# Reciprocal square roots moved from one GpSimd power instruction to ten VectorE instructions, in a two-slot hybrid network kernel

## The chip, the cores and the metric

The kernel runs on one core of one Trainium2 chip. The metric is the device time of one launch in microseconds (us). The engines are TensorE (PE, with its weight loads shown apart as PEld), VectorE (DVE), ScalarE (ACT), GpSimd (POOL) and SyncE (SP, which issues the DMAs). Each runs its own instruction stream in order, and they meet at semaphores only.

## What is computed

The reference is a two-layer network over token blocks. Its chain of residual steps, and the two places that the change is about, are these:

```python
x = x + _L0_attn_a_ref(_layernorm(x), ...)   # two-way state-space block
x = x + _L0_ffn_ref(_layernorm(x), ...)      # eight experts, a norm inside each
x = x + _L0_attn_b_ref(_layernorm(x), ...)   # linear attention
x = x + _L0_ffn_ref(_layernorm(x), ...)      # the same experts again
x = x + _L1_attn_a_ref(_layernorm(x), ...)   # retention, with a norm per head (group norm)
x = x + _L1_ffn_ref(_layernorm(x), ...)      # attention, then eight wider experts
x = x + _L1_attn_b_ref(_layernorm(x), ...)   # latent attention
x = x + _L1_ffn_ref(_layernorm(x), ...)      # attention and wider experts again

# inside _L0_ffn_ref: every expert's hidden row is normalised
h = _ln(jnp.einsum('td,edh->teh', xf, w1) + b1, ln1_g, ln1_b)   # (x - mu) * rsqrt(var + 1e-5) * g + b

# inside _L1_attn_a_ref: every head's output is normalised
out = (out - mean) * jax.lax.rsqrt(var + EPS)
```

So a reciprocal root is needed for each token and expert (512 tokens by 8 experts, held as 128 partitions by 32 values) and for each token and head (512 by 16, held as 128 by 64).

## The kernel before

The input is eight blocks of 512 tokens by 128 features. Two blocks are in flight at a time, one in each of two **slots** (s = 0 and 1) that have their own arena in SBUF and their own four PSUM banks; names in the rows below leave the slot number out. The list `steps` (function `schedule`) is the network as a row of named steps; `head` is its part up to and with the retention, `tail` the rest. The program first runs the head alone in slot 1 ("enter"), then three times a loop body in which slot 0 does the whole network for one block while slot 1 does the tail for its block and then the head for the next one ("pair"), and last one such body without the new head ("last"). Function `interleave` merges the two slots' steps into one order by lengths written out by hand (`LENGTH`), in sections: a step's function on an engine is a generator, and each `yield` in it ends a section. The same merged order rules on all engines. So an engine that waits for one slot's data holds back the other slot's work behind it.

The steps that matter here:

- `moe0_in` (the experts' entry, twice in each head). VectorE works out the router and each expert's variance (lines 875 and 878, eight times each), adds the constants (880, 881) and raises `expert_var`. GpSimd takes the variances to the power -0.5 in one instruction (889) and raises `expert_root`. VectorE then splits the roots into three bf16 parts (`split3`, lines 502 to 511), TensorE turns them (860), ScalarE copies them out (898), and the experts' matrix products (905, 909) follow.
- `ret_out` (the end of the retention, once in each head). VectorE makes mean and variance per head (1311 to 1317) and raises `var`; GpSimd takes the power (1328) and raises `rstd`; VectorE scales, applies the norm's weight and bias and the gate (1320 to 1323), and the step `project` goes on with TensorE (1013, 1019) and the residual add (1033).
- The layer norms (`norm_stats`, `norm_pool`, `norm_apply`, lines 419 to 439) have a power of their own on GpSimd, of 128 by 4 values (439). The change leaves it as it is.
- The wider experts of the second layer, `moe1`: TensorE's second product (1579) fills a PSUM bank that VectorE adds into the sum (1600); the next second product waits until that add has emptied the bank.
- `attend`: attention, in which TensorE (1404, 1431, 1440) and ScalarE (1472) work in turn and VectorE has little to do (1456, 1457).
- `c.link(ins)`: the instruction raises a semaphore of its own engine when done, and the engine waits for it before it goes on. A row of linked instructions runs strictly one after the other.
- `leave`: at the end of each body the SP queue clears every semaphore of the two slots one by one (lines 402 and 403) before it lets the engines start the next one. The names come from the table `RAISES`: 127 clears before the change.

Of the kernel before, what the change touches and what calls it, by code (L numbers as in the profile page):

```python
# [11 lines left out]
BF16 = mybir.dt.bfloat16  # L12
ALU = mybir.AluOpType
# [3 lines left out]
P = 128  # L17
T = 512
NT = T // P
SLOTS = 2  # L20
H = 16
HD = P // H
HP = H // 2
E = 8
# [9 lines left out]
MASKED = -1.0e30  # L34

# [9 lines left out]
def layout(sections):  # L45
# [58 lines left out]
    "moe0_in": {"exped": 1, "weighed": 1, "expert_var": 1, "expert_root": 1, "root_parts": 1,  # L104
# [12 lines left out]
    "ret_out": {"var": 1, "rstd": 1, "context": 1, "bank2": 1, "bank3": 1},  # L117
# [173 lines left out]
def network(nc, x, wts, rows, consts, tables, out):  # L291
    steps = schedule()
    prog = Program(nc, steps)
    stack = ExitStack()
    with stack:
        def sb(name, shape, dt=FP32):
            return stack.enter_context(nc.sbuf_tensor(name, shape, dt))
# [27 lines left out]
        ce = sb("ce", [P, E])  # L325
# [3 lines left out]
        mhalf64 = sb("mhalf64", [P, NT * H])  # L329
        mhalf = mhalf64[:, 0:NT * E]  # L330
# [21 lines left out]
        var = lambda s: sm(s, 32, NT)  # L352
        rstd = lambda s: sm(s, 36, NT)
# [4 lines left out]
        def over_tokens(ap):  # L358

            return ap.unsqueeze(1).to_broadcast([P, NT, ap.shape[1]])  # L360
# [52 lines left out]
        v, a, g, pe = nc.vector, nc.scalar, nc.gpsimd, nc.tensor  # L413
# [27 lines left out]
        def turn(c, s, src, b, last_j=0, identity=None, reverse=False):  # L441

            for t in range(NT):
                at = (NT - 1 - t if reverse else t) * P
                last = pe.matmul(bank(s, b)[:, at:at + P], src[:, t, :], identity, is_transpose=True,  # L445
                                 start=True, stop=True)
            last.then_inc(c.fills(b), 1)

# [327 lines left out]
        rvar = lambda s: ar(s, RT + 104, NT * E)  # L776
# [63 lines left out]
        quad = lambda s: rrest(s)  # L840
# [24 lines left out]
        def moe0_in_v(c, s, arg):  # L865
# [15 lines left out]
            v.tensor_tensor(rvar(s).rearrange("p (t e) -> p t e", t=NT), quad(s), over_tokens(ce[:, :]), ALU.add).then_inc(c.raises("expert_var"), 1)  # L881
            yield
            v.wait_ge(c.sem("expert_root"), c.nth("expert_root"))
            split3(c, rroot(s), [rparts(s)[:, :, k, :] for k in range(3)], rrest(s)).then_inc(c.raises("root_parts"), 1)

        def moe0_in_p(c, s, arg):
            yield
            g.wait_ge(c.sem("expert_var"), c.nth("expert_var"))
            g.tensor_tensor(rroot(s).rearrange("p t e -> p (t e)"), rvar(s), mhalf[:, :], ALU.pow).then_inc(c.raises("expert_root"), 1)
# [414 lines left out]
        def ret_out_v(c, s, arg):  # L1304
# [19 lines left out]

        def ret_out_p(c, s, arg):
            yield
            g.wait_ge(c.sem("var"), c.nth("var"))
            g.tensor_tensor(ar(s, NMP, NT * H), ar(s, NM, NT * H), mhalf64[:, :], ALU.pow).then_inc(c.raises("rstd"), 1)
# [341 lines left out]
        POOL.update({"moe0_in": moe0_in_p, "moe0_out": moe0_out_p})  # L1670
# [4 lines left out]
        POOL.update({"stack": stack_p, "ret_out": ret_out_p})  # L1675
# [68 lines left out]
        @block.gpsimd  # L1744
        def _(pool):
            pool.memset(mhalf64[:, :], -0.5).then_inc(setup["mhalf_ready"], 1)
# [224 lines left out]
```

## Time and profile before

| what | us |
|---|---|
| median of 3 runs (lowest to highest) | 7229.8 (7221.32 to 7236.04) |
| the profiled execution, its own time | 7239.51 |
| its span, first to last instruction | 7237.7 |
| PE busy in the span | 5268.5 (73%) |
| DVE busy | 3986.9 (55%) |
| ACT busy | 2556.9 (35%) |
| POOL busy | 954.5 (13%) |

The mean granted clock of TensorE over the span was 0.798 of full speed. In the chain of work that ended last, followed back from the last instruction, PE has 47% of the span, DVE 25%, ACT 11% and POOL 3%; 9% is time in which the profile shows no cause. No engine is busy all the time: the time is set by two latency chains, one for each slot, that share in-order engines. So what an instruction is worth depends on the place in which it stands: where another engine's work of the other slot goes on meanwhile, its duration costs nothing, and where all engines wait for it, it costs all of it. The timelines below show which is the case for each place.

### The profile page before, as it was taken

How to read it: one execution, taken by the hardware profiler on the slowest of the kernel's cores; microseconds unless marked ns; L12 is line 12 of the kernel's file. 1: busy time of each engine (PE TensorE's matmuls, PEld its weight loads, DVE VectorE, ACT ScalarE, POOL GpSimd, SP SyncE). 2: the span in 40 equal slices, each digit the busy share in tenths (PEclk: the TensorE clock that was granted, in tenths of full speed). 3: DMA queues.
4: the chain of work that ended last, by engine and by line, in shares of the span. 5: the costliest groups of instructions: out<-in, count | busy, mean ns of one | idle time of the engine just before them, and what ended most of it. 6: DMA issues, size and time to landing. Idle time of an engine off the chain costs nothing.

```text
span 7237.7 us, 62015 instructions
## 1 busy us (share of the span) xinstructions
PE 5268.5 (73%) x22636; PEld 2406.7 (33%) x22636; DVE 3986.9 (55%) x7760; ACT 2556.9 (35%) x3394; POOL 954.5 (13%) x437
## 2 busy tenths in 40 slices
PE   4655777777876777777776678777787767777857
PEld 2232243233324233334232324323323423432423
DVE  5656665527654765534763575562666375654133
ACT  2322523254342442245324243324433434233413
POOL 2202200003101220001200121010220022000000
PEclk8776887788878797788778789768877868777968
DMA  1000001000001000100000000020000000010010
GB/s 69 0 16 15 0 17 30 15 4 16 14 1 28 6 0 17 30 14 3 17 14 17 17 1 17 1 43 4 8 10 14 17 17 0 17 30 15 2 30 2
DMA packets 54782, 106.77 MB, mean 15 GB/s; under 512 B 8128, under 2 KB 43712, under 8 KB 47936
## 3 DMA queue, kind: packets, MB, share of 16 engines
q1 hardware_dynamic: 54464, 102.66, 6.5%
q8 instruction: 184, 3.01, 0.2%
q14 instruction: 134, 1.10, 0.1%
HBM read 74.18 MB, written 28.44 MB: 14 GB/s over the span
## 4 chain that ended last, share of the span: by engine, by line
PE 47%; DVE 25%; ACT 11%; issue 9%; DMA 4%; POOL 3%; SPq 1%; DVEq 0%; POOLq 0%; ACTq 0%; PEldq 0%
PE bank L1431 6%; PE bank L1579 6%; PE bank L1569 6%; PE bank L1343 5%; DVE arena L1356 5%; ACT arena L1472 4%; PE bank L669 4%; PE bank L1404 3%; PE bank L909 3%; DVE arena L702 3%; PE bank L919 2%; DVE arena L697 1%; POOL arena L708 1%; PE bank L445 1%; ACT L1472 1%
## 5 line engine op out<-in xcount | busy, mean ns | idle before, releaser
L1472 ACT ACTIVATE arena<-bank 128x1024 f32<-128x1024 f32 (+3 forms) x768 | 704.7, 918 | 741.0 <-PE bank L1404 481.2
L1356 DVE TENSOR_REDUCE arena<-bank 128x1 f32<-128x512 f32 (+3 forms) x1536 | 850.5, 613 | 193.8 <-PE bank L1343 126.8
L1343 PE MATMUL bank<-arena 48*128 48x512 bf16 (+3 forms) x1536 | 674.2, 507 | 273.9 <-DVE arena L1356 180.8
L708 POOL TENSOR_TENSOR arena<-arena 128x1024 f32<-128x1024 f32 x256 | 603.6, 2358 | 1679.9 <-DVE arena L702 1667.4
L1431 PE MATMUL bank<-arena 128*9 128x512 f32 (+3 forms) x3072 | 770.8, 582 | 8.4 <-ACT arena L1472 8.4
L702 DVE TENSOR_TENSOR_SCAN arena<-arena 128x1024 f32<-128x1024 f32 x256 | 687.5, 2686 | 56.4 <-ACT arena L682 49.1
L669 PE MATMUL bank<-arena,consts 128*128 128x512 f32 x1024 | 598.7, 716 | 70.5 <-POOL arena L708 70.5
L439 POOL TENSOR_TENSOR small<-small,mhalf 128x4 f32<-128x4 f32 x120 | 122.1, 1018 | 3573.1 <-DVE small L424 3572.4
L1569 PE MATMUL bank<-arena,weights 128*128 128x512 f32 x1024 | 522.2, 638 | 77.9 <-ACT arena L1588 77.9
L1579 PE MATMUL bank<-weights,arena 128*128 128x128 f32 x4096 | 502.5, 282 | 34.1 <-DVE arena L1600 34.1
L1404 PE MATMUL bank<-arena 51*128 51x512 bf16 (+2 forms) x1536 | 303.4, 384 | 305.7 <-ACT arena L1472 239.1
L1579 PEld LDWEIGHTS bank<-weights,arena 128*128 128x128 f32 x4096 | 491.8, 198 | 94.0 <-issue 92.3
L1600 DVE SCALAR_TENSOR_TENSOR arena<-bank,arena 128x128 f32<-128x128 f32 x512 | 143.8, 343 | 598.7 <-PE bank L1579 598.7
L1588 ACT ACTIVATE arena<-bank,weights 128x512 f32<-128x512 f32 x512 | 345.5, 686 | 345.5 <-PE bank L1569 339.4
L1343 PEld LDWEIGHTS bank<-arena 48*128 48x128 bf16 x1536 | 138.3, 103 | 764.8 <-DVE arena L1356 449.3
L697 DVE TENSOR_TENSOR arena<-arena,bank 128x1024 f32<-128x1024 f32 x256 | 308.8, 1206 | 112.9 <-PE bank L657 112.6
L682 ACT ACTIVATE arena<-arena,weights 128x511 f32<-128x511 f32 x512 | 340.7, 714 | 77.3 <-DVE arena L702 53.6
L1404 PEld LDWEIGHTS bank<-arena 51*128 51x128 bf16 x1536 | 76.1, 94 | 811.0 <-ACT arena L1472 626.2
L941 DVE SCALAR_TENSOR_TENSOR arena<-bank,weights,arena 128x512 f32<-128x512 f32 x256 | 189.7, 749 | 251.5 <-PE bank L909 233.6
L669 PEld LDWEIGHTS bank<-arena,consts 128*128 128x128 f32 x1024 | 214.4, 223 | 320.6 <-issue 196.9
L688 ACT COPY arena<-bank 128x512 f32<-128x512 f32 x256 | 148.3, 579 | 460.1 <-PE bank L657 415.0
L445 PE MATMUL bank<-consts,W 128*128 128x128 f32 x256 | 65.8, 406 | 335.2 <-DVE W L429 330.5
(285 smaller groups left out, 6929.6 us busy)
## 6 DMA issues: line engine op xcount, KB each, us to landing
parts<-arena SPq DMA_DIRECT2D x128, 192.0 KB, 3.1
arena<-parts SPq DMA_DIRECT2D x128, 192.0 KB
arena<-parts SPq DMA_DIRECT2D x128, 128.0 KB
weights<-in_wts SPq DMA_DIRECT2D x1, 9213.0 KB, 27.8
arena<-in_tables SPq DMA_DIRECT2D x32, 256.0 KB, 2.9
arena<-parts SPq DMA_DIRECT2D x128, 64.0 KB
X<-in_x SPq DMA_DIRECT2D x8, 256.0 KB, 3.3
out<-X SPq DMA_DIRECT2D x8, 256.0 KB, 2.3
```

Source lines behind the costliest of these rows:

```text
L669: last = pe.matmul(bank(s, 2 + h)[:, :], I, BX(s, n)[:, h, :], start=n == 0, stop=n == NS - 1)
L697: v.tensor_tensor(BX(s, n), halves(ar(s, DX, 1024)), bank(s, 0)[:, :].unsqueeze(1).to_broadcast([P, 2, T]), ALU.mult).then_inc(c.drains(0), 1)
L702: v.tensor_tensor_scan(flat, ar(s, RING + 1024 * (n % 2), 1024), flat, 0.0, ALU.mult, ALU.add).then_inc(c.raises("state"), 1)
L708: g.tensor_tensor(BX(s, n), BX(s, n), CB(s, n).unsqueeze(1).to_broadcast([P, 2, T]), ALU.mult).then_inc(c.raises("state_c"), 1)
L1343: last = pe.matmul(bank(s, qt)[:, 0:n], stacks(s, QS)[r, h // 2, qt * P:(qt + 1) * P], stacks(s, KS)[r, h // 2, 0:n], start=True, stop=not ...
L1356: v.tensor_reduce(minus_max(s)[:, qt, h:h + 1], bank(s, qt)[:, 0:n], AXX, ALU.max, negate=True).then_inc(c.drains(qt), 1)
L1404: last = pe.matmul(bank(s, par)[:, 0:T - q0], stacks(s, KS)[r, a2, kt * P:(kt + 1) * P], stacks(s, QS)[r, a2, q0:T], start=True, stop=not ...
L1431: last = pe.matmul(bank(s, b)[at:at + HD + 1, q0:T], vaug(s)[:, kt, 2 * a2 + par, :], pair_probs(s, kt, T - q0)[:, par, :], start=kt == 0, ...
L1472: a.activation(pair_probs(s, kt, n), both_banks(s, 0, n), ACT.Exp, scale=SCORE_SCALE).then_inc(c.drains(1), 1)
L1569: pe.matmul(bank(s, j % 2)[:, :], w("We1", e * H1 + j * P, P), ar(s, OT1, T), start=True, stop=True).then_inc(c.fills(j % 2), 1)
L1579: last = pe.matmul(bank(s, 2)[:, t * P:(t + 1) * P], h1(s, e, j)[:, t * P:(t + 1) * P], w("We2", (e * 4 + j) * P, P), start=j == 0, stop=j ...
L1588: a.activation(h1(s, e, j), bank(s, j % 2)[:, :], ACT.Gelu, bias=w("be1", e * 4 + j, 1)).then_inc(c.drains(j % 2), 1)
```

## The change

The two powers on GpSimd go (`moe0_in_p` and `ret_out_p` are deleted, with the semaphores `expert_var` and `expert_root`; `ret_out` no longer raises `var` and `rstd`, which the layer norms still use). In their place VectorE calls a new function, which takes half of the value's bits away from a constant to get a first guess and improves it by three Newton steps: ten linked instructions. For the experts they stand right behind line 881, in the same section; for the retention they stand in the next section, just ahead of the scaling. The tile of constants -0.5 shrinks from 64 columns to 4.

```diff
+ROOT_GUESS = float(0x5F3759DF)
...
+        def root_vector(c, root, x, scratch):
+
+            c.link(v.tensor_scalar(root.bitcast(I32), x.bitcast(I32), -0.5, ROOT_GUESS, ALU.mult, ALU.add))
+            for _ in range(3):
+                c.link(v.scalar_tensor_tensor(scratch, x, -0.5, root, ALU.mult, ALU.mult))
+                c.link(v.tensor_tensor(scratch, scratch, root, ALU.mult))
+                c.link(v.scalar_tensor_tensor(root, scratch, 1.5, root, ALU.add, ALU.mult))
...
-            v.tensor_tensor(rvar(s).rearrange("p (t e) -> p t e", t=NT), quad(s), over_tokens(ce[:, :]), ALU.add).then_inc(c.raises("expert_var"), 1)
-            yield
-            v.wait_ge(c.sem("expert_root"), c.nth("expert_root"))
+            c.link(v.tensor_tensor(rvar(s).rearrange("p (t e) -> p t e", t=NT), quad(s), over_tokens(ce[:, :]), ALU.add))
+            root_vector(c, rroot(s).rearrange("p t e -> p (t e)"), rvar(s), rrest(s).rearrange("p t e -> p (t e)"))
+            yield
             split3(c, rroot(s), [rparts(s)[:, :, k, :] for k in range(3)], rrest(s)).then_inc(c.raises("root_parts"), 1)
...
-            v.tensor_scalar(mean, mean, 1.0 / HD, 1e-5, ALU.mult, ALU.add).then_inc(c.raises("var"), 1)
-            yield
-            v.wait_ge(c.sem("rstd"), c.nth("rstd"))
+            c.link(v.tensor_scalar(mean, mean, 1.0 / HD, 1e-5, ALU.mult, ALU.add))
+            yield
+            root_vector(c, ar(s, NMP, NT * H), mean, ar(s, NMR, NT * H))
             c.link(v.tensor_tensor(groups(o), groups(o), wide(ar(s, NMP, NT * H)), ALU.mult))
```

**First place:** VectorE in the loop body, where slot 1 ends its retention (arena1, lines 1316 to 1323) while slot 0 adds up its last wider experts (arena0, line 1600). Before:

```order
L1316 TENSOR_REDUCE arena1<-arena1 128x64
L1317 TENSOR_SCALAR arena1<-arena1 128x64
L1600 SCALAR_TENSOR_TENSOR arena0<-bank01,arena0 128x128 x4
L1320 TENSOR_TENSOR arena1<-arena1 128x512
L1322 TENSOR_TENSOR arena1<-arena1,rows 128x512 x2
L1323 TENSOR_TENSOR arena1<-arena1 128x512
L1600 SCALAR_TENSOR_TENSOR arena0<-bank01,arena0 128x128 x8
```

The same place with the change; its lines 1320, 1321, 1599, 1324, 1326 and 1327 are the lines 1316, 1317, 1600, 1320, 1322 and 1323 of before, and 452 to 456 are the new function, whose last three rows come three times:

```order
L1320 TENSOR_REDUCE arena1<-arena1 128x64
L1321 TENSOR_SCALAR arena1<-arena1 128x64
L1599 SCALAR_TENSOR_TENSOR arena0<-bank01,arena0 128x128 x4
L452 TENSOR_SCALAR arena1<-arena1 128x64
L454 SCALAR_TENSOR_TENSOR arena1<-arena1 128x64
L455 TENSOR_TENSOR arena1<-arena1 128x64
L456 SCALAR_TENSOR_TENSOR arena1<-arena1 128x64
...
L1324 TENSOR_TENSOR arena1<-arena1 128x512
L1326 TENSOR_TENSOR arena1<-arena1,rows 128x512 x2
L1327 TENSOR_TENSOR arena1<-arena1 128x512
L1599 SCALAR_TENSOR_TENSOR arena0<-bank01,arena0 128x128 x8
```

The ten instructions stand between the first add of slot 0 and the scaling, where VectorE waited for GpSimd; nothing else has moved.

**Second place:** VectorE where slot 0 enters its first experts (arena0) while slot 1 ends a step and begins the layer norm of the next (small1, X1, W1). Before:

```order
L974 TENSOR_TENSOR X1<-X1,arena1 128x512
L880 TENSOR_TENSOR arena0<-arena0 128x32
L881 TENSOR_TENSOR arena0<-arena0,ce 128x32
L419 BN_STATS small1<-X1 128x6 x4
L422 BN_AGGR small1<-small1 128x2 x4
L424 TENSOR_SCALAR small1<-small1 128x4
L429 TENSOR_SCALAR W1<-X1,small1 128x128 x4
L502 CAST arena0<-arena0 128x4x8
```

With the change (lines 978, 889, 890, 420, 423, 425, 430 and 511 are the rows above):

```order
L978 TENSOR_TENSOR X1<-X1,arena1 128x512
L889 TENSOR_TENSOR arena0<-arena0 128x32
L890 TENSOR_TENSOR arena0<-arena0,ce 128x32
L452 TENSOR_SCALAR arena0<-arena0 128x32
L454 SCALAR_TENSOR_TENSOR arena0<-arena0 128x32
L455 TENSOR_TENSOR arena0<-arena0 128x32
L456 SCALAR_TENSOR_TENSOR arena0<-arena0 128x32
...
L420 BN_STATS small1<-X1 128x6 x4
L423 BN_AGGR small1<-small1 128x2 x4
L425 TENSOR_SCALAR small1<-small1 128x4
L430 TENSOR_SCALAR W1<-X1,small1 128x128 x4
L511 CAST arena0<-arena0 128x4x8
```

The ten instructions now stand ahead of slot 1's layer norm, which they did not have to pass before.

**Third place:** GpSimd around the place at which slot 1 runs its second experts and ends its retention, before:

```order
L439 TENSOR_TENSOR small1<-small1,mhalf64 128x4 x3
L889 TENSOR_TENSOR arena1<-arena1,mhalf64 128x32
L439 TENSOR_TENSOR small1<-small1,mhalf64 128x4 x2
L439 TENSOR_TENSOR small0<-small0,mhalf64 128x4
L1114 MEMSET arena1 128x2048
L1328 TENSOR_TENSOR arena1<-arena1,mhalf64 128x64
L439 TENSOR_TENSOR small0<-small0,mhalf64 128x4
```

and with the change (line 440 is line 439 of before, 1118 is 1114):

```order
L440 TENSOR_TENSOR small1<-small1,mhalf 128x4 x5
L440 TENSOR_TENSOR small0<-small0,mhalf 128x4
L1118 MEMSET arena1 128x2048
L440 TENSOR_TENSOR small0<-small0,mhalf 128x4
L1749 REGISTER_ALU
```

The two large powers are gone, and the small ones of the layer norms no longer queue behind them.

## Rows read from the trace of the kernel before

**Rows 1.** The page: the span, and the chain by engine.

```profile
span 7237.7 us, 62015 instructions
...
PE 47%; DVE 25%; ACT 11%; issue 9%; DMA 4%; POOL 3%; SPq 1%; DVEq 0%; POOLq 0%; ACTq 0%; PEldq 0%
```

**Rows 2.** Groups of POOL by form: count, busy us, mean ns, idle before and releaser.

```profile
L889 POOL TENSOR_TENSOR arena<-arena,mhalf 128x32 f32<-128x32 f32 x16 | 86.8, 5428 | 367.4 <-DVE arena L881 367.4
L1328 POOL TENSOR_TENSOR arena<-arena,mhalf 128x64 f32<-128x64 f32 x8 | 84.4, 10547 | 617.2 <-DVE arena L1317 617.2
```

**Rows 3.** Groups of DVE by form.

```profile
L1228 DVE SCALAR_TENSOR_TENSOR arena<-arena,consts 128x128 f32<-128x128 f32 x16 | 5.6, 352 | 0.6
L510 DVE TENSOR_TENSOR arena<-arena 128x64 f32<-128x64 f32 x24 | 5.4, 225 | 0.8
L510 DVE TENSOR_TENSOR arena<-arena 128x128 f32<-128x128 f32 x16 | 4.7, 293 | 0.6
L510 DVE TENSOR_TENSOR arena<-arena 128x32 f32<-128x32 f32 x16 | 3.1, 192 | 0.6
L502 DVE CAST arena<-arena 128x32 bf16<-128x32 f32 x16 | 2.8, 175 | 33.2 <-POOL arena L889 33.2
```

**Rows 4.** Timeline, head alone in slot 1: start, us, engine, line [idle before].

```profile
341.10 0.18 DVE L502 CAST arena<-arena 128x32 bf16<-128x32 f32 x1 [5.54 <-POOL arena L889]
...
561.28 0.69 DVE L1320 TENSOR_TENSOR arena<-arena 128x512 f32<-128x512 f32 x1 [10.66 <-POOL arena L1328]
```

**Rows 5.** Timeline where slot 0 enters its first experts.

```profile
976.97 0.86 DVE L419 BATCH_NORM_STATS2 small<-X 128x6 f32<-128x128 f32 x4
...
978.28 0.17 DVE L424 TENSOR_SCALAR small<-small 128x4 f32<-128x4 f32 x1
982.52 1.01 POOL L439 TENSOR_TENSOR small<-small,mhalf 128x4 f32<-128x4 f32 x1
983.56 1.11 DVE L429 TENSOR_SCALAR W<-X,small 128x128 f32<-128x128 f32 x4 [5.12 <-POOL small L439]
...
984.73 1.11 PE L445 MATMUL bank<-consts,W 128*128 128x128 f32 x4 [14.22 <-DVE W L429]
984.74 1.80 POOL L1114 MEMSET arena<- 128x2048 f32 x1 [1.21 <-DVE W L429]
...
985.03 1.55 DVE L509 CAST arena<-arena 128x32 bf16<-128x32 f32 x1
```

**Rows 6.** Timeline of PE, slot 0: after the second experts' roots, and after the retention.

```profile
1137.52 0.09 PEld L860 LDWEIGHTS bank<-identb,arena 128*24 128x24 bf16 x1 [0.23 <-issue]
...
1327.32 0.42 PEld L1013 LDWEIGHTS bank<-consts,arena 128*128 128x128 f32 x4 [0.86 <-issue]
```

**Rows 7.** Timeline of DVE, slot 1: what follows L881 at its first and second experts.

```profile
1932.05 0.26 DVE L1456 RECIPROCAL arena<-bank 128x16 f32<-128x16 f32 x1 [9.68 <-PE bank L1440]
...
2095.64 0.26 DVE L1456 RECIPROCAL arena<-bank 128x16 f32<-128x16 f32 x1 [26.84 <-PE bank L1440]
```

**Rows 8.** Timeline, slot 1 ends its retention beside slot 0's wider experts.

```profile
2284.49 1.13 DVE L1600 SCALAR_TENSOR_TENSOR arena<-bank,arena 128x128 f32<-128x128 f32 x4 [0.25 <-PE bank L1579]
...
2287.98 3.73 PE L1579 MATMUL bank<-weights,arena 128*128 128x128 f32 x32
...
2294.91 0.69 DVE L1320 TENSOR_TENSOR arena<-arena 128x512 f32<-128x512 f32 x1 [9.28 <-POOL arena L1328]
...
2297.69 1.12 DVE L1600 SCALAR_TENSOR_TENSOR arena<-bank,arena 128x128 f32<-128x128 f32 x4
...
2298.96 5.55 PE L1579 MATMUL bank<-weights,arena 128*128 128x128 f32 x32 [7.25 <-DVE arena L1600]
```

**Rows 9.** Stretch of that place: PE, PEld, DVE, ACT, POOL busy, then granted clock.

```profile
2291.70:2295.00 3.30, 0.01 (x1) 0.00 (x0) 0.10 (x1) 0.00 (x0) 3.17 (x1) 1.00 0.00 0
```

**Rows 10.** Chain of waits at a body's end: start, us, what (two clears of 127).

```profile
2315.38 0.03 SPq L402
...
2315.43 0.03 SPq L402
```

More of the change, by code:

```diff
@@ L12 @@
 BF16 = mybir.dt.bfloat16
+I32 = mybir.dt.int32
 ALU = mybir.AluOpType
@@ L103 @@
     "combine": {"mixed": 1, "bank0": 1, "bank1": 1, "bank2": 1},
-    "moe0_in": {"exped": 1, "weighed": 1, "expert_var": 1, "expert_root": 1, "root_parts": 1,
+    "moe0_in": {"exped": 1, "weighed": 1, "root_parts": 1,
                 "bank0": 2, "bank1": NT, "bank2": NT, "bank3": 1},
@@ L116 @@
     "ret_pair": {"retained": 1, "bank0": 1, "bank1": 1},
-    "ret_out": {"var": 1, "rstd": 1, "context": 1, "bank2": 1, "bank3": 1},
+    "ret_out": {"context": 1, "bank2": 1, "bank3": 1},
     "attn_in": {"q_parts": 1, "k_parts": 1, "bank0": 1, "bank1": 1, "bank2": 1},
@@ L328, in network @@
         half_bg = sb("half_bg", [P, 1])
-        mhalf64 = sb("mhalf64", [P, NT * H])
-        mhalf = mhalf64[:, 0:NT * E]
+        mhalf = sb("mhalf", [P, NT])
         ARENA = 11968
@@ L880, in moe0_in_v @@
             c.link(v.tensor_tensor(quad(s), quad(s), rroot(s), ALU.add))
-            v.tensor_tensor(rvar(s).rearrange("p (t e) -> p t e", t=NT), quad(s), over_tokens(ce[:, :]), ALU.add).then_inc(c.raises("expert_var"), 1)
+            c.link(v.tensor_tensor(rvar(s).rearrange("p (t e) -> p t e", t=NT), quad(s), over_tokens(ce[:, :]), ALU.add))
+            root_vector(c, rroot(s).rearrange("p t e -> p (t e)"), rvar(s), rrest(s).rearrange("p t e -> p (t e)"))
             yield
-            v.wait_ge(c.sem("expert_root"), c.nth("expert_root"))
             split3(c, rroot(s), [rparts(s)[:, :, k, :] for k in range(3)], rrest(s)).then_inc(c.raises("root_parts"), 1)
-        def moe0_in_p(c, s, arg):
-            yield
-            g.wait_ge(c.sem("expert_var"), c.nth("expert_var"))
-            g.tensor_tensor(rroot(s).rearrange("p t e -> p (t e)"), rvar(s), mhalf[:, :], ALU.pow).then_inc(c.raises("expert_root"), 1)
         def moe0_in_s(c, s, arg):
@@ L1323, in ret_out_v @@
             v.tensor_tensor(o, o, ar(s, CT, T), ALU.mult).then_inc(c.raises("context"), 1)
-        def ret_out_p(c, s, arg):
-            yield
-            g.wait_ge(c.sem("var"), c.nth("var"))
-            g.tensor_tensor(ar(s, NMP, NT * H), ar(s, NM, NT * H), mhalf64[:, :], ALU.pow).then_inc(c.raises("rstd"), 1)
         def query_tiles(causal, kt):
@@ L1669, in network @@
         VECTOR.update({"moe0_in": moe0_in_v, "moe0": moe0_v, "moe0_first": moe0_v, "moe0_out": moe0_out_v})
-        POOL.update({"moe0_in": moe0_in_p, "moe0_out": moe0_out_p})
+        POOL.update({"moe0_out": moe0_out_p})
         TENSOR.update({"moe0_in": moe0_in_t, "moe0": moe0_t, "moe0_first": moe0_t, "moe0_out": moe0_out_t})
@@ L1674, in network @@
                        "ret_pair": ret_pair_v, "ret_out": ret_out_v})
-        POOL.update({"stack": stack_p, "ret_out": ret_out_p})
+        POOL.update({"stack": stack_p})
         TENSOR.update({"project": project_t, "linear": linear_t, "ret_in": ret_in_t, "ret_pair_first": ret_pair_t,
@@ L1745, in _ @@
         def _(pool):
-            pool.memset(mhalf64[:, :], -0.5).then_inc(setup["mhalf_ready"], 1)
+            pool.memset(mhalf[:, :], -0.5).then_inc(setup["mhalf_ready"], 1)
             pool.wait_ge(setup["mhalf_ready"], 1)
```

## The prediction

> **What bounds the kernel now.** I read the page first, for the span and the chain that ended last; then the groups of GpSimd and VectorE instructions; then the timeline at each kind of place where a large power runs; and last the granted clock at the one place where TensorE stops for it. The span is 7237.7 us, and PE has only 47% of the chain, DVE 25%, with POOL at 3% [rows 1]. So no engine is the bound, and an instruction counts where every engine waits for it. The two large powers take 5.43 us (16 of them) and 10.55 us (8 of them), 171 us together [rows 2]. The reader should not take that for the stake: most of it lies beside other work. The 24 powers fall into seven kinds of place, and the timeline tells for each who waits.
>
> 1. The head alone in slot 1, once. Nothing else runs; VectorE sits idle 5.54 us for each of two expert powers and 10.66 us for the retention's [rows 4], and all engines wait behind it.
> 2. Slot 0's first experts, four times. VectorE doesn't wait for the large power itself: it goes on with slot 1's layer norm. But the small power of that norm queues behind the large one on GpSimd: its input is ready at 978.28 + 0.17 = 978.45, it starts at 982.52, and VectorE idles 5.12 us until 983.56. TensorE has then been idle for 14.22 us [rows 5].
> 3. Slot 0's second experts, four times. VectorE idles 5.54 us here too (six such waits make the 33.2 us of [rows 3], two of them the head's), but TensorE works at the other slot's attention, and when it comes to the first product that needs the roots, its row names no wait, only "issue" [rows 6].
> 4. Slot 0's retention, four times. The same: the projection's first weight load shows "issue" [rows 6].
> 5. and 6. Slot 1's first and second experts, three times each. VectorE's next instruction waits for TensorE anyway, 9.68 and 26.84 us [rows 7].
> 7. Slot 1's retention beside slot 0's last wider experts, three times. VectorE idles 9.28 us; slot 0's add (line 1600) stands behind the wait, so the second product (line 1579) that needs its bank emptied starts only at 2298.96, after 7.25 us in which TensorE does nothing, and then takes 5.55 us where the same 32 products took 3.73 just before [rows 8].
>
> **The change, part by part.** *The price of ten instructions.* At the experts they are 128 by 32, at the retention 128 by 64. A two-input VectorE instruction from SBUF takes 192 ns at 32 and 225 ns at 64 columns; linked as these are, 0.04 us and 0.03 us of idle time come before each (0.6 us over 16, 0.8 over 24) [rows 3]. That makes 10 x 0.23 = 2.3 us for the experts and 10 x 0.26 = 2.6 us for the retention. Two forms have no row at this width. The six instructions with a scalar and two tensors I bound by 352 against 293 ns at 128 columns [rows 3], 0.06 us each more, 0.36 us a train; from below they can't be cheaper than the plain ones by anything that shows (the cheapest row of this width is 175 ns [rows 3]). I take the plain price, since the dearer row reads its scalar from a column and these have it in the instruction. The guess, on integers, lies between 0.18 us and the slowest cast of its width, 1.55 us [rows 5]; I take 0.19, because the 1.55 ran beside a GpSimd fill and none stands beside a train. At the far ends a train is 0.36 + 1.36 = 1.7 us longer.
>
> *The two powers removed* take 5.43 and 10.55 us [rows 2], 28 and 47 times a VectorE instruction of the same size. The Trainium skill ("GPSIMD Engine Reference", section 3.1 Elementwise) has GpSimd at about half of VectorE's rate for two-input elementwise work. Put against the ten instructions as an estimate, that rule would make the power some 0.4 us and the change a loss of about 2 us at each of the seven exposed places of kinds 1 and 2, 13 us in all. The trace doesn't bear it out for a power: the row decides, so it gets no chance below.
>
> *Kind 1:* the ten stand where the wait was. 2 x (5.54 - 2.3) + (10.66 - 2.6) = 6.5 + 8.1 = 14.6 us.
>
> *Kind 2:* here the change moves work to a busier place: the ten stand ahead of slot 1's layer norm on VectorE, and the normalisation, its turning on TensorE and the next step wait behind them. The norm's statistics end 2.3 us later, at 980.75; the small power then finds GpSimd free, takes 1.01 us, and with 0.1 us for two hand-overs VectorE goes on at 981.86 instead of 983.56. So 1.7 us are won, four times: 6.8 us. All engines are waiting there, so it moves all.
>
> *Kinds 3 to 6:* nothing. The cover is slot 1's or slot 0's attention on TensorE and ScalarE. If that cover were gone, kind 3 would give 4 x 3.2 = 13 us more; the rows say that it isn't. The added VectorE time meets idle time of 9.68 and 26.84 us at kinds 5 and 6 [rows 7] and costs nothing; at kinds 3 and 4 the train is shorter than the wait that it replaces.
>
> *Kind 7:* slot 0's first add ends at 2284.49 + 1.13 = 2285.62; with the train the scaling starts at 2288.2 instead of 2294.91. From the scaling to the next add it takes 2297.69 - 2294.91 = 2.78 us, so VectorE is there at 2291.0. What is late next is TensorE: its product ends at 2287.98 + 3.73 = 2291.71 [rows 8]. The add starts at 2291.75, 5.9 us earlier, with 0.7 us in hand for a dearer train. The clock comes on top: TensorE's idle time falls from 7.25 to about 1.3 us, and through the first 3.3 us of today's gap the granted clock is still 1.00, 2.4 GHz [rows 9]. So the next product should take 3.73, not 5.55 us: 1.8 more. 3 x 7.77 = 23.3 us.
>
> *The rest:* two names less in two slots are four semaphore clears less of 127, 0.05 us each [rows 10], at four body ends: 0.8 us. The smaller fill of -0.5 is done while the weights load: nothing.
>
> Sum: 14.6 + 6.8 + 23.3 + 0.8 = 45.5 us. The profiled execution took 7239.51 us, 9.7 more than the median of the runs, 7229.8, and would come to 7194.0; I take the saving off the median: 7184.3, so **7184**.
>
> **The rivals.**
>
> *The clock falls all the same at kind 7* (the shorter gap lands badly, or the clock is granted by more than this gap). For it: today it does fall there. Against it: it holds for 3.3 us of idle time first [rows 9]. Only the 1.8 us go, three times: saving 40.0, time 7190.
>
> *The guess is held up by GpSimd.* The cast beside the fill took 1.55 instead of 0.18 us [rows 5]. If the same met the train at the seven places of kinds 1 and 2: 7 x 1.37 = 9.6 us less saved, time 7194. Against it: the order has no GpSimd instruction beside a train at these places. The Trainium skill ("Advanced Engine Details and Errata", VectorE Performance Modes, Mode Summary) says that GpSimd shares VectorE's second SBUF port, and that two-port Vector instructions and GpSimd ones block each other; a single-input instruction such as the guess would be of that sort. The trace agrees for the fill, not for the power: the layer norm's small instructions ran undisturbed beside it.
>
> *Kind 7 is hidden after all:* something besides the bank holds the product of line 1579, and the wait turns into another. Against it: its inputs are from a step before, and the row names the add. Saving 22.2, time 7208.
>
> *Slower: the train costs what it replaces.* Each instruction waits for the one before to have written, and if such an instruction on these forms takes p us, ten take T = 10p. Beyond T = 3.3 us kind 7 loses too; the saving is then 2 x (5.54 - T) + (10.66 - T) + 4 x (4.0 - T) + 3 x (9.3 - T) + 0.8 = 66.4 - 10T (4.0 is what a free GpSimd alone would give at kind 2: 983.56 - 978.45 - 1.11), and up to 5.5 us of clock. It is nothing at p = 0.66 and 24 us of loss at p = 0.9: 7253. For it: a cast of this width took 1.55 us. Against it: all undisturbed rows of this width are between 175 and 192 ns, a third of that. That the change doesn't do what it says, because the train is as long as the power at kind 1 (p = 0.55), is the same rival further down: 66.4 - 55 + 5.5 = 17 us saved, 7213.
>
> **How the numbers follow.** Chances: the forecast 0.78; the clock rival 0.07; the held guess 0.03; kind 7 hidden 0.05; a dear train 0.07, of it 0.04 about no change and 0.03 a loss. About 0.2%, 14.5 us, is what a measurement of this kernel can tell from no change. The first four are faster by more: 0.93; same 0.04; slower 0.03. The forecast's own range: the far ends of the unknown prices cost 7 x 1.7 at kinds 1 and 2 and 3 x 1.0 at kind 7, 15 us, which leaves 30 saved, 7200; below, nothing is cheaper than the rows, and the 7 us by which the runs of before lie about their median give 7177. For what the clock elsewhere may do with shifted work I go to 7172, and to 7203 above, which takes in the first two rivals: **7172 to 7203**.
>
> **What would show it.** In the profile of the changed kernel: GpSimd without the two groups; ten new VectorE rows of about 0.19 us (experts) and 0.22 us (retention); about 2.3 us between line 881's successor and the split in the head alone; at kind 2 VectorE's idle time ahead of the normalisation down from 5.12 to about 1.1 us; at kind 7 TensorE's wait for the add down from 7.25 to 1.3 us and the next 32 products at 3.7 us. VectorE's busy time grows by about 16 x 1.9 + 8 x 2.2 = 48 us without lengthening anything. I am wrong if the new rows are above 0.3 us, if TensorE waits longer at kinds 3 to 6 than before, or if the span shrinks by less than 30 us although the three waits went as said.

## The result and the profile after

The changed kernel takes 7186.4 us (median of 14 runs, 7170.2 to 7202.2) beside 7233.9 us for the kernel before on the same chip (14 runs, 7204.9 to 7245.3). The ratio is 0.9939, with a 95% interval of 0.9930 to 0.9947. That is 38 to 51 us saved, and the medians differ by 47.6. The forecast was 45.5 saved and 7184 in all.

In the fences of timelines below, the columns are the start in us, the duration, the engine, the line, the operation with its tiles, and in brackets the idle time of the engine before it and what ended it. The first fence is from the page of the changed kernel: the span, the engines' busy time, and the chain that ended last, by engine. It answers to [rows 1].

```profile
span 7177.4 us, 62225 instructions
...
PE 5241.3 (73%) x22636; PEld 2393.2 (33%) x22636; DVE 4036.7 (56%) x8000; ACT 2555.1 (36%) x3394; POOL 782.8 (11%) x413
...
PE 45%; DVE 25%; issue 12%; ACT 11%; DMA 4%; POOL 3%; SPq 1%; DVEq 0%; POOLq 0%; ACTq 0%; PEldq 0%
```

GpSimd has lost 171.7 us (954.5 before), VectorE has gained 49.8 (3986.9 before), and the chain has the same shares of DVE and POOL as before. So the shares of the whole would not have told a reader that 45 us were to be had.

The groups of GpSimd in the changed kernel (count, busy us, mean ns, idle before and its releaser). The two groups of [rows 2] are gone, and what is left is the scan's, the small power of the layer norms and the fill:

```profile
L717 POOL TENSOR_TENSOR arena<-arena 128x1024 f32<-128x1024 f32 x256 | 603.1, 2356 | 1682.6 <-DVE arena L711 1674.5 <-ACT arena L697 8.1
L440 POOL TENSOR_TENSOR small<-small,mhalf 128x4 f32<-128x4 f32 x120 | 122.0, 1017 | 4665.2 <-DVE small L425 4664.5
L1118 POOL MEMSET arena<- 128x2048 f32 x32 | 57.7, 1805 | 40.3 <-DVE W L430 40.3
```

The new groups of VectorE by form, with the same columns. They answer to the rows 192 and 225 ns of [rows 3]:

```profile
L454 DVE SCALAR_TENSOR_TENSOR arena<-arena 128x32 f32<-128x32 f32 x48 | 9.2, 192 | 1.6
L455 DVE TENSOR_TENSOR arena<-arena 128x32 f32<-128x32 f32 x48 | 9.2, 192 | 1.6
L454 DVE SCALAR_TENSOR_TENSOR arena<-arena 128x64 f32<-128x64 f32 x24 | 5.4, 225 | 0.8
L452 DVE TENSOR_SCALAR arena<-arena 128x32 int32<-128x32 int32 x16 | 2.9, 182 | 0.5
L452 DVE TENSOR_SCALAR arena<-arena 128x64 int32<-128x64 int32 x8 | 1.5, 191 | 0.2
```

The two forms that had no row before cost what was taken for them: an instruction with a scalar and two tensors is no dearer than a plain two-input one (192 and 192 ns), and the guess on integers takes 182 and 191 ns.

**The head alone** (the first of its two experts, and its retention), which answers to [rows 4]:

```profile
338.51 0.19 DVE L890 TENSOR_TENSOR arena<-arena,ce 128x32 f32<-128x32 f32 x1
...
340.98 0.18 DVE L511 CAST arena<-arena 128x32 bf16<-128x32 f32 x1
...
548.54 0.20 DVE L1321 TENSOR_SCALAR arena<-arena 128x64 f32<-128x64 f32 x1
...
551.33 0.69 DVE L1324 TENSOR_TENSOR arena<-arena 128x512 f32<-128x512 f32 x1
```

From the variances to the split it is 340.98 - 338.51 = 2.47 us, where it was 5.73; from the variances to the scaling 2.79, where it was 10.86.

**Slot 0's first experts**, which answers to [rows 5]:

```profile
966.17 0.19 DVE L890 TENSOR_TENSOR arena<-arena,ce 128x32 f32<-128x32 f32 x1
...
969.97 0.17 DVE L425 TENSOR_SCALAR small<-small 128x4 f32<-128x4 f32 x1
970.22 1.01 POOL L440 TENSOR_TENSOR small<-small,mhalf 128x4 f32<-128x4 f32 x1 [7.51 <-DVE small L425]
971.26 1.11 DVE L430 TENSOR_SCALAR W<-X,small 128x128 f32<-128x128 f32 x4 [1.12 <-POOL small L440]
...
972.43 1.80 POOL L1118 MEMSET arena<- 128x2048 f32 x1 [1.21 <-DVE W L430]
...
972.72 1.55 DVE L518 CAST arena<-arena 128x32 bf16<-128x32 f32 x1
```

The small power starts 0.25 us after its input instead of 4.2, and VectorE idles 1.12 us instead of 5.12. From the variances (966.17) to the normalisation (971.26) it is 5.09 us, where it was 6.70.

**Slot 1's retention beside slot 0's wider experts**, which answers to [rows 8]:

```profile
2268.74 1.13 DVE L1599 SCALAR_TENSOR_TENSOR arena<-bank,arena 128x128 f32<-128x128 f32 x4 [0.31 <-PE bank L1578]
...
2269.78 0.18 DVE L452 TENSOR_SCALAR arena<-arena 128x64 int32<-128x64 int32 x1
...
2272.16 3.73 PE L1578 MATMUL bank<-weights,arena 128*128 128x128 f32 x32
2272.34 0.69 DVE L1324 TENSOR_TENSOR arena<-arena 128x512 f32<-128x512 f32 x1
...
2275.93 1.13 DVE L1599 SCALAR_TENSOR_TENSOR arena<-bank,arena 128x128 f32<-128x128 f32 x4 [0.73 <-PE bank L1578]
...
2277.21 3.81 PE L1578 MATMUL bank<-weights,arena 128*128 128x128 f32 x32 [1.31 <-DVE arena L1599]
```

From the first add to the second product it is 2277.21 - 2268.74 = 8.47 us, where it was 2298.96 - 2284.49 = 14.47. TensorE's idle time fell from 7.25 to 1.31 us, and the 32 products behind it from 5.55 to 3.81. The add now waits 0.73 us for TensorE's product, which is the 0.7 us in hand that the prediction had.

### The profile page after: what moved, and what is told of

The parts are those of the page before. It is cut to its first block, busy times and chain, and to the rows that moved or that the text cites. A ratio compares the mean times of both kernels' runs of the same rounds, so it can differ in the third digit from the quotient of the medians.

```text
span 7177.4 us, 62225 instructions
## 1 busy us (share of the span) xinstructions
PE 5241.3 (73%) x22636; PEld 2393.2 (33%) x22636; DVE 4036.7 (56%) x8000; ACT 2555.1 (36%) x3394; POOL 782.8 (11%) x413
## 3 DMA queue, kind: packets, MB, share of 16 engines
q14 instruction: 137, 1.12, 0.1%
## 4 chain that ended last, share of the span: by engine, by line
PE 45%; DVE 25%; issue 12%; ACT 11%; DMA 4%; POOL 3%; SPq 1%; DVEq 0%; POOLq 0%; ACTq 0%; PEldq 0%
PE bank L1430 6%; DVE arena L1355 5%; PE bank L1578 5%; PE bank L1342 5%; PE bank L1568 4%; ACT arena L1471 4%; PE bank L678 4%; PE bank L1403 3%; PE bank L913 3%; DVE arena L711 3%; PE bank L923 2%; DVE arena L706 1%; POOL arena L717 1%; ACT L1471 1%; DMA parts<-arena 1%
## 5 line engine op out<-in xcount | busy, mean ns | idle before, releaser
L1568 PEld LDWEIGHTS bank<-arena,weights 128*128 128x128 f32 x1024 | 184.9, 200 | 362.3 <-ACT arena L1587 243.6
```

Source lines behind the costliest of these rows:

```text
L1568: pe.matmul(bank(s, j % 2)[:, :], w("We1", e * H1 + j * P, P), ar(s, OT1, T), start=True, stop=True).then_inc(c.fills(j % 2), 1)
```

## The experiments

The theory is the prediction's: only three kinds of place are open (the head alone; slot 0's first experts; slot 1's retention beside the wider experts), each by what its timeline shows, and all other places are covered. The rivals differ by run. The lengths of places below are differences of starts in the timelines, as in the three readings above; a place has the same length at each of its repeats in one run to within some hundredths, with one exception that is named where it comes. The runs' times are medians, each beside the kernel before on the same chip.

### Experts alone, retention alone

Both are the kernel before with a train of ten only where a condition says so; elsewhere GpSimd keeps its power. The semaphores stay.

```diff
+        def by_vector(c, s, what):
+            return what == "experts"          # the other run: what == "retention"
...
+            if by_vector(c, s, "experts"):
+                v.wait_ge(c.sem("expert_var"), c.nth("expert_var"))
+                root_vector(c, rroot(s).rearrange("p t e -> p (t e)"), rvar(s), rrest(s).rearrange("p t e -> p (t e)")).then_inc(c.raises("expert_root"), 1)
...
+            if by_vector(c, s, "experts"):
+                return
```

> The ten VectorE instructions at the experts' roots only; the retention's root stays a GpSimd power, and all semaphores stay. Theory (only the places count at which every engine waits): the head alone gives 2 x 3.3 us and slot 0's first experts 4 x 1.6 us, the other ten expert roots nothing: 13 us saved, ratio to the kernel before 0.998. Rival A (the removed GpSimd time counts, 16 x 5.43 of 171 us, so half of the whole saving): 24 us saved, 0.9967. Rival B (a saving at slot 0's second experts too, where VectorE stops waiting 5.5 us): 13 + 4 x 3.3 = 26 us, 0.9964.

> The ten VectorE instructions at the retention's root only; the experts' roots stay GpSimd powers. Theory: the head alone gives 8.1 us, slot 1's retention beside slot 0's last wider experts 3 x 7.7 us, slot 0's retention nothing: 31 us saved, ratio 0.9957, with TensorE's wait there at 1.3 us and the next 32 products at 3.8 us. Rival A (half of the saving, as the removed GpSimd time is half): 24 us, 0.9967. Rival B (slot 0's retention gives its 8 us too): 31 + 4 x 8.1 = 64 us, 0.9912.

Measured: the experts alone 7210.7 us, ratio 0.9969 (0.9958 to 0.9981); the retention alone 7205.0, ratio 0.9960 (0.9947 to 0.9973). The two savings, 22 and 29 us by the ratios, make 51 together, by their intervals as much as the whole change's 38 to 51. The retention came out as the theory had it (TensorE's wait at slot 1's retention is 1.31 us there and the 32 products behind it take 3.81), and its rival of 64 us is outside the interval; its rival of 24 us is inside and is not excluded by this time. The time of the experts alone doesn't separate: its interval is 14 to 30 us, the theory's 13 is at its edge, and both rivals (24 and 26) are well inside. The rows do separate: the two places in the head alone are 3.26 us shorter, the four of slot 0's first experts 1.74 us each, together 13.5 us, and at slot 0's second experts the first product that needs the roots comes 8.46 us after the variances, as before. So by its rows the change there is what the theory says, and the time holds some 9 us more that stand at none of these places (below). The next pair of runs settles it against these rivals: there the covered places, slot 0's second experts among them, have the train by themselves.

### The open places alone, the covered places alone

The same edit with the condition by place; the numbers are the prediction's kinds.

```diff
+        def by_vector(c, s, what):
+            return place(c, s, what) in (1, 2, 7)      # the other run: in (3, 4, 5, 6)
```

> The ten VectorE instructions at ten of the 24 places only: the head alone, slot 0's first experts, slot 1's retention (the places called open). The fourteen others keep the GpSimd power. Theory: the whole saving but for the semaphore clears, 44 us, ratio 0.9939. Rival (the covered places give their share): 10 of 24 places, or 4 + 6 of 16 + 8 roots by GpSimd time 75 of 171 us: 20 us, 0.9972.

> The other way round: the ten VectorE instructions at the fourteen covered places only (slot 0's second experts and retention, slot 1's first and second experts), the GpSimd power at the ten open ones. Theory: no change, ratio 1.000, though GpSimd loses 96 us of work, VectorE's idle time 50 us or so, and VectorE gains 29 us of work. Rival A (the covered places give something): 0.996 or below. Rival B (added VectorE work costs there): 14 x 2 us, 1.004.

Measured: the open places alone 7183.4 us, ratio 0.9923 (0.9909 to 0.9938), and the covered places alone 7233.7, ratio 1.0001 (0.9992 to 1.0010). The theory's 0.9939 for the open places lies 0.0001 outside that interval; the rival's 0.9972 is far from it. The covered places give nothing, within 7 us either way, although GpSimd loses more than half of its powers there. Its groups of large powers in that run, with the same columns as above:

```profile
L1363 POOL TENSOR_TENSOR arena<-arena,mhalf 128x64 f32<-128x64 f32 x4 | 42.2, 10545 | 307.3 <-DVE arena L1347 307.3
...
L919 POOL TENSOR_TENSOR arena<-arena,mhalf 128x32 f32<-128x32 f32 x6 | 32.6, 5426 | 59.1 <-DVE arena L906 59.1
```

Of the 171.2 us in [rows 2], 74.8 are left; 96.4 us of GpSimd's work went and the time stayed. This pair is the strongest evidence that the place decides and not the count.

### Six steps, and two

The train is made longer or shorter everywhere.

```diff
-            for _ in range(3):
+            for _ in range(6):          # the other run: range(2)
```

> Six Newton steps in place of three at all 24 places: 19 instructions in a train, 4.3 us at the experts and 4.9 us at the retention, 2.0 and 2.3 us more than the changed kernel; the output stays a reciprocal root. Theory (formula of the prediction with the measured prices): the head alone loses 2 x 2.0 + 2.3, slot 0's first experts 4 x 2.0, slot 1's retention 3 x (2.3 - 0.7, the time that VectorE now waits there for TensorE); the fourteen covered places lose nothing. 19 us slower than the changed kernel, ratio to the kernel before 0.9965. Rival (each added VectorE instruction counts wherever it stands): 16 x 2.0 + 8 x 2.3 = 50 us slower than the changed kernel, ratio 1.0005.

> Two Newton steps in place of three at all places (seven instructions, 1.6 and 1.8 us); the roots are less exact. Theory: the head alone gains 2 x 0.67 + 0.78, slot 0's first experts 4 x 0.67, slot 1's retention nothing, since TensorE's product ends last there by 0.7 us already: 4.8 us faster than the changed kernel, ratio to the kernel before 0.9932. Rival (slot 1's retention gains as well): 7 us faster, which the profile shows as a wait of TensorE below 1.3 us.

Measured: six steps 7222.4 us beside 7233.7, ratio 0.9979 (0.9965 to 0.9992); two steps 7189.7, ratio 0.9933 (0.9918 to 0.9949), which cannot be told from three. For two steps the rows separate the theory from its rival: TensorE's wait at slot 1's retention stays at 1.31 us, and it is VectorE that idles longer there, 1.51 us instead of 0.73.

```profile
2271.99 1.13 DVE L1599 SCALAR_TENSOR_TENSOR arena<-bank,arena 128x128 f32<-128x128 f32 x4 [1.51 <-PE bank L1578]
...
2273.26 3.81 PE L1578 MATMUL bank<-weights,arena 128*128 128x128 f32 x32 [1.31 <-DVE arena L1599]
```

Against the changed kernel's 0.9939, six steps lose 0.0040, 29 us. That is nominally more than the 19 expected, whose 0.9965 is at the edge of the interval; the rival's 50 us (1.0005) is outside. The rows show one cost that the expectation did not have. From the timeline of TensorE at slot 1's retention in the run with six steps (2270.92 is the product before the wait, 2277.47 the one behind it):

```profile
2270.92 3.73 PE L1578 MATMUL bank<-weights,arena 128*128 128x128 f32 x32
...
2277.47 5.44 PE L1578 MATMUL bank<-weights,arena 128*128 128x128 f32 x32 [2.82 <-DVE arena L1599]
```

The gap is 1.51 us longer than with three steps, where nine more instructions at 0.26 us less the 0.73 us in hand should make it 1.6, but the products behind it take 5.44 instead of 3.81 us. The stretches of that place (busy us and count of PE, PEld, DVE, ACT, POOL, then the granted clock, the DMA share and GB/s):

```profile
2272.00:2276.00 4.00, 2.65 (x24) 2.46 (x23) 3.69 (x10) 0.00 (x0) 0.00 (x0) 1.00 0.00 0
2276.00:2278.50 2.50, 1.03 (x9) 1.06 (x10) 1.32 (x5) 0.00 (x0) 0.00 (x0) 1.00 0.00 0
2278.50:2282.00 3.50, 3.50 (x19) 3.50 (x19) 0.00 (x0) 0.00 (x0) 0.00 (x0) 0.53 0.02 5
2282.00:2286.00 4.00, 3.33 (x24) 2.85 (x23) 2.95 (x13) 0.58 (x1) 0.00 (x0) 0.93 0.00 0
```

The clock held (1.00, 2.4 GHz) through the whole gap and for the first microsecond of the products, and was at 1.2 GHz (0.53 in the mean) only then. By place, six steps cost 2 x 2.03 + 2.33 = 6.4 us in the head alone, 3 x 2.24 + 2.03 = 8.8 at slot 0's first experts (the last repeat is the exception), and 3 x (1.51 + 1.63) = 9.4 at slot 1's retention, 24.6 us in all; 4.9 of these are the clock, and without them it would have been 19.7, about the 19 that was expected.

### Nine steps at the retention, and five

To find where the clock still holds, the retention's train alone was set to nine steps and to five (five in a single execution).

```diff
-            root_vector(c, ar(s, NMP, NT * H), mean, ar(s, NMR, NT * H))
+            root_vector(c, ar(s, NMP, NT * H), mean, ar(s, NMR, NT * H), 9)     # the other run: 5
```

> Nine Newton steps at the retention's root only (28 instructions, 7.2 us in place of 2.6), three at the experts'; the output stays a reciprocal root. It sets TensorE's wait at slot 1's retention to 1.3 + 4.65 - 0.7 = 5.2 us, between the 1.3 of the changed kernel and the 7.25 of before, and asks whether the granted clock falls there again. Theory: the head alone loses 4.65 us and that place 3 x 3.9 us, 16 us slower than the changed kernel without the clock (ratio 0.9962); since the clock fell 4 us into the gap before, it falls here too, and the 32 products after it take over 5 us, 3 x 1.5 us more (0.9968). Rival (the clock holds through a gap of 5 us): the products stay at 3.8 us. Slot 0's retention, four times, loses nothing by either.

> Five Newton steps at the retention (16 instructions, 4.1 us), three at the experts: TensorE's wait at slot 1's retention becomes 1.3 + 1.56 - 0.7 = 2.1 us, between the 1.3 us through which the clock held and the 2.8 us after which it fell in the run with six steps. One look: either the 32 products after it take 3.8 us (the clock holds) or 5.2 us and more (it falls already). The prediction's reading, that the clock holds through any gap under the 3.3 us seen at 1.00, says 3.8; the run with six steps speaks for a fall that comes after TensorE has begun again.

Measured: nine steps 7220.0 us, ratio 0.9979 (0.9968 to 0.9990); five steps 7198.8 us in their one execution. TensorE's products behind the wait with nine steps, and the stretch around their start (columns as in the fence of stretches above):

```profile
2276.28 6.36 PE L1578 MATMUL bank<-weights,arena 128*128 128x128 f32 x32 [5.51 <-DVE arena L1599]
```

```profile
2274.00:2276.20 2.20, 0.00 (x0) 0.00 (x0) 2.10 (x6) 0.00 (x0) 0.00 (x0) 0.68 0.00 0
2276.20:2280.00 3.80, 3.72 (x17) 3.75 (x18) 0.00 (x0) 0.00 (x0) 0.00 (x0) 0.50 0.02 4
```

And with five steps:

```profile
2280.32 3.81 PE L1578 MATMUL bank<-weights,arena 128*128 128x128 f32 x32 [2.05 <-DVE arena L1599]
```

```profile
2280.30:2284.00 3.70, 3.68 (x32) 3.63 (x32) 0.00 (x0) 0.00 (x0) 0.00 (x0) 1.00 0.02 4
```

So behind a gap of 1.31 and of 2.05 us the same 32 products take 3.81 us at 2.4 GHz, and behind 2.82 and 5.51 us they take 5.44 and 6.36 us with a stretch at 1.2 GHz. With nine steps the place is only 1.33 us shorter than with the power on GpSimd, although the train is 3.4 us shorter than the power in the head alone (7.45 against 10.86). Two things take the rest. The power had begun beside slot 0's first add, at 2284.32, 1.30 us before that add ended, and the train has to stand behind the add on VectorE; and the 32 products behind the gap take 6.36 us, where they took 5.55.

```profile
2284.32 10.55 POOL L1328 TENSOR_TENSOR arena<-arena,mhalf 128x64 f32<-128x64 f32 x1 [83.48 <-DVE arena L1317]
```

The sum by places is 6.5 + 3.4 + 6.5 + 3 x 1.33 + 0.9 = 21 us saved, 0.9971, inside the interval.

### The train behind the other slot's work

The same ten instructions, moved behind the end of the section: first at all experts, then only at slot 0's first ones.

```diff
-            root_vector(c, rroot(s).rearrange("p t e -> p (t e)"), rvar(s), rrest(s).rearrange("p t e -> p (t e)"))
             yield
+            root_vector(c, rroot(s).rearrange("p t e -> p (t e)"), rvar(s), rrest(s).rearrange("p t e -> p (t e)"))
...
+            late = c.part != "enter" and s == 0 and c.pos == [kind for kind, _ in steps].index("moe0_in")
+            # second run: ahead of the yield if not late, behind it if late
```

> The same ten instructions at the experts' roots, but moved behind the yield, straight ahead of the split into parts; nothing else. Theory (what counts is the place): at slot 1's first and second experts they now stand behind VectorE's wait for TensorE and ahead of a product that TensorE waits for: 6 x 2.25 = 13.5 us lost. At slot 0's first experts the layer norm goes 2.3 us earlier but the split 2.3 later, and the guess now starts beside GpSimd's fill: if the fill holds it as it held the cast, the guess row there reads about 1.6 us and the place loses 0.5 us, if not it gains 0.9. In all 10 to 15 us slower than the changed kernel, ratio to the kernel before 0.9955. Rival (only the number of instructions counts): as the changed kernel, 0.9939.

> The changed kernel, with the ten instructions behind the yield only where slot 0 enters its first experts (four places), as in the run with all of them late; elsewhere as the changed kernel. Theory (the late run's rows hold place by place): the split's last product for TensorE starts 7.2 instead of 8.6 us after the variances, since the cast no longer meets GpSimd's fill, 4 x 1.4 = 5.5 us faster than the changed kernel, and slot 1's experts lose nothing: ratio to the kernel before 0.993, by rows that show 7.2 us at the four places and 11.5 and 28.5 us at slot 1's. Rival (the layer norm's earlier end counts in full): 2.3 us more at each place, 9 us faster.

> The changed kernel once more, on the same chip and beside the same runs of the kernel before as the run with the late place, so that the two can be compared: 0.9939 as measured, within 0.993 to 0.9947. The two theories on the late place differ from it by 5.5 and 9 us.

Measured: late at all experts 7203.9 us, ratio 0.9962 (0.9949 to 0.9974), as the theory has it and outside the 0.9939 of its rival. At slot 1's experts the train now stands behind VectorE's wait for TensorE's attention, and is not hidden any more. Timelines of slot 1's first experts in the run with late trains, then in the changed kernel:

```profile
1911.16 0.29 DVE L1456 TENSOR_TENSOR arena<-bank,arena 128x128 f32<-128x128 f32 x1
1911.37 0.17 DVE L452 TENSOR_SCALAR arena<-arena 128x32 int32<-128x32 int32 x1
...
1914.72 0.39 PE L869 MATMUL bank<-identb,arena 128*24 128x128 bf16 x4 [3.23 <-DVE arena L520]
```

```profile
1908.02 0.19 DVE L456 SCALAR_TENSOR_TENSOR arena<-arena 128x32 f32<-128x32 f32 x1
...
1915.70 0.26 DVE L1455 RECIPROCAL arena<-bank 128x16 f32<-128x16 f32 x1 [7.49 <-PE bank L1439]
...
1917.31 0.39 PE L869 MATMUL bank<-identb,arena 128*24 128x128 bf16 x4 [0.98 <-DVE arena L520]
```

TensorE waits 3.23 us for the split parts instead of 0.98: the same ten instructions cost nothing ahead of the 7.49 us wait, and 2.3 us behind it, six times.

At slot 0's first experts alone the late train wins by the rows: from the variances to the normalisation 2.84 us instead of 5.09, and from the variances to the turning product 7.23 instead of 8.60, four times 1.4 us, where the expectation for all experts had 0.9 at most. In the whole time it can't be seen: 7187.2 us, ratio 0.9929 (0.9912 to 0.9946), beside 7180.8 and 0.9926 (0.9913 to 0.9940) for the changed kernel once more.

The two traces show why 5.5 us don't show in a pair of times. Their spans are 7184.3 us for the late one (mean granted clock 0.800) and 7173.8 us (0.801), but the late one is 10.8 us behind already where slot 0 reaches its first experts for the first time (the variances stand at 967.72 and at 956.94), ahead of the first instruction in which the two programs differ. Most of that comes from two stretches in which TensorE does the same products at 1.2 GHz in one execution and at 2.4 GHz in the other: from 302 us in the head alone (granted clock 0.69 in the mean, against 1.00), and from 762 us (0.56 against 1.00). Two groups of products from these stretches, the late one first:

```profile
305.63 5.99 PE L748 MATMUL bank<-arena,weights 128*128 128x512 f32 x8 [0.94 <-DVE arena L741]
...
765.60 3.62 PE L565 MATMUL bank<-weights,arena 128*128 128x32 f32 x16
```

```profile
304.72 3.67 PE L748 MATMUL bank<-arena,weights 128*128 128x512 f32 x8 [0.94 <-DVE arena L741]
...
760.99 1.97 PE L565 MATMUL bank<-weights,arena 128*128 128x32 f32 x16
```

From the first late train to the end the late trace wins back 0.3 us, not 5.5. So these runs neither show a gain in time nor speak against one: it is smaller than what identical instructions differ by from one execution to the next, and no version was found that is measurably faster than the changed one.

## Why the prediction was right

The time (7186.4 against 7184), the sign and the three places all came as forecast. Point by point:

- **The price of ten instructions.** 2.3 and 2.6 us were forecast; the head alone shows 2.47 from the variances' start to the split's, of which 0.19 is the variances' own instruction, and 2.79, of which 0.20. The takes for the two forms without a row held, and the far ends of their bounds (0.06 us each, 1.36 for the guess) didn't come. VectorE's busy time grew by 49.8 us where 48 was forecast.
- **Kind 1**, 14.6 us: 2 x 3.26 + 8.07 = 14.6.
- **Kind 2**, 6.8 us: 4 x 1.61 = 6.4. The step of the small power that no longer queues is right to 0.1 us, and the 1.12 us that VectorE still idles is that power with its hand-overs.
- **Kinds 3 to 6**, nothing: the run with the train at these places alone gave 1.0001. One sign of being wrong did appear, in a size that doesn't matter: TensorE waits 0.07 us longer for the split roots at kinds 5 and 6 (0.98 instead of 0.91, and 1.72 instead of 1.64), 0.4 us in all; at kind 3 there is no such wait before or after.
- **Kind 7**, 23.3 us: 3 x (6.00 + 1.74) = 23.2. "What is late next is TensorE", 0.7 us in hand, is the row with 0.73.
- **The rivals.** The clock did not fall behind the shorter gap, the guess was not held up (182 ns in the mean), kind 7 was not hidden, and the train was not dear.

The clears at a body's end, 127 before and 123 after, run from 7.39 to 7.15 us in the second body and are 0.23 or 0.24 us shorter in each of the four, 0.9 us where 0.8 was forecast. The sum from the rows of after is 14.6 + 6.4 + 23.2 + 0.9 = 45.1 us, inside the measured 38 to 51. That the medians differ by 47.6, only 2 us from the forecast, is closer than these measurements can tell.

**Two things were weaker than they read.** First, the argument on the clock: "through the first 3.3 us of today's gap the granted clock is still 1.00" was taken as room for a gap of 1.3 us. It was enough for that, but not as a rule: in the run with six steps the clock held through a gap of 2.82 us as well, and yet fell once TensorE had begun again. What a gap costs is read from the products behind it, not from the clock inside it. With a train 2.3 us longer, as with six steps, the same argument would have been too good by 3 x 1.6 us.

Second, the profiled executions. They differ by 60.3 us in span (7237.7 and 7177.4), 15 more than the places sum to. Most of that is which execution was profiled: the one of before lies 5.6 us above its median (7239.5 against 7233.9), the one of after 7.2 below (7179.2 against 7186.4). The times of one kernel go with TensorE's mean granted clock. On the chip of the runs with six and with two steps, the kernel before ran 25 times: the four executions at a clock of 0.796 took 7241.4 us in the mean, the eight at 0.797 took 7237.9, the six at 0.798 7234.4, the four at 0.799 7226.4 and the three at 0.800 7222.3. The eleven with six steps go from 7186.1 us at 0.804 to 7225.8 and 7234.8 at 0.795. So one and the same kernel moves by some 20 us and more with it, without any change in the program. The clock isn't all: TensorE's waits for data that a DMA brings add up to 178.5 us in the trace of before, 170.7 in that of after, and 168.7 in that of the experts alone.

So a pair of traces must be compared place by place here, and only medians span by span. Such a drift may also be why the experts alone gave some 9 us above their rows and the open places alone came out at the edge of their interval; that is argued and not shown by a run made for it.

## What to carry to other kernels

Before a slow instruction is replaced, sort its copies by place, and ask at each who is idle until it ends: here 24 instructions of 171 us were worth 45 us, all of it at ten places, and taking out 96 us of GpSimd's work at the other fourteen changed nothing. Look also at what queues behind the slow instruction on its own engine (here a 1 us power of another slot), since its wait can be the one that counts. Put the replacement ahead of a wait of its new engine, not behind it: the same ten instructions cost nothing on one side of a 7.5 us wait, and 2.3 us on the other. And before a gain of a few us is looked for in the whole time, compare executions of one unchanged program: here they differ by more than 20 us.

## What the runs showed of the hardware

**The clock after a gap.** As shown above: 32 products take 3.81 us behind gaps of 1.31 and 2.05 us, 5.44 behind 2.82 and 6.36 behind 5.51, and with 2.82 the clock fell from 2.4 to 1.2 GHz only after TensorE had started again. Each of these times is the same in all three repeats to 0.02 us, but all at this one place of the program, with the same work ahead of the gap; other places were not tried. The cost doesn't grow with the gap's length alone: behind the 7.25 us of the kernel before, the products take 5.55 us [rows 8], less than behind 5.51. There more of the stretch at 1.2 GHz lay inside the gap: 0.60 in the mean over its last 4.0 us is 3.2 us at 1.2 GHz, where 0.68 over 2.2 us, with nine steps, is 1.4. The stretch of the kernel before, columns as above:

```profile
2295.00:2299.00 4.00, 0.04 (x1) 0.07 (x1) 3.71 (x8) 0.00 (x0) 0.00 (x0) 0.60 0.00 0
```

**A fill on GpSimd holds up a cast, but not a two-input instruction.** In the kernel before and in the changed one, the cast of slot 0's first experts runs beside the fill of 1.80 us and takes 1.55 us [rows 5]. With the late train it comes after the fill and takes 0.18 us, while a two-input instruction of the train ran beside the fill at its usual 0.19. The guess, which has one tensor as input, ended as the fill began, so no run shows whether the fill would hold it. From the timeline of that run:

```profile
959.43 0.17 DVE L452 TENSOR_SCALAR arena<-arena 128x32 int32<-128x32 int32 x1
...
959.57 1.80 POOL L1118 MEMSET arena<- 128x2048 f32 x1 [1.21 <-DVE W L430]
...
959.86 0.19 DVE L455 TENSOR_TENSOR arena<-arena 128x32 f32<-128x32 f32 x1
...
962.11 0.18 DVE L518 CAST arena<-arena 128x32 bf16<-128x32 f32 x1
```

The Trainium skill ("Advanced Engine Details and Errata", VectorE Performance Modes, Mode Summary) says that VectorE's second SBUF port is shared with GpSimd, and that two-port Vector instructions and GpSimd's block each other. The trace agrees in that one kind of instruction is held, 1.37 us here, and another beside the same fill is not; which of VectorE's modes each one ran in, no run here shows. So 1.37 us of the changed kernel at slot 0's first experts are still this meeting, four times, and the late train is what took them away.
